# Order of TensorE's matmuls in the attention units of a macaron block: scores interleaved, turned output one unit sooner

### Which function is being tuned?

```python
x = L0_attn_x                                  # (16, 512, 128), 16 heads of 8
x = x + 0.5 * ffn(layernorm(x))                # ternary weights, 128 -> 512 -> 128, exact gelu
x = x + attn(layernorm(x))
x = x + 0.5 * ffn(layernorm(x))

# attn
scores = einsum('bhqd,bhkd->bhqk', q, k) * scale
attn = softmax(scores, axis=-1)
out = einsum('bhqk,bhkd->bhqd', attn, v)       # then the output projection, plus bo
```

### What does the change do?

In every unit that has both, the order is now shifted 0, score 1, score 0, shifted 1; before, it was shifted 0, shifted 1, score 0, score 1 except where the maxima are turned. The output of a group is turned one unit sooner, in a unit in which maxima are turned too; there the maxima are turned behind the second shifted matmul rather than first, the output behind them, and then the half block follows. The order of `ring` is changed with it, and so is the order of the exponentials and of the copy of the maxima on ScalarE.

```diff
-PV_AT, O_OUT, TURN_O = (5, 7, 9, 11), 12, 14
+PV_AT, O_OUT, TURN_O = (5, 7, 9, 11), 12, 13
...
+        def turned_at(k):
+
+            g, rest = divmod(k - LEAD - TURN_O, UNITS_OF_GROUP)
+            return g if g >= 0 and rest == 0 else None
+
         ring, place = [], {}
         for k in range(UNITS + LEAD):
             v, ago = divmod(k - TURN, UNITS_OF_PAIR)
-            if ago == 0 and 0 <= v < LAST_PAIR:
-                ring.append(("max", v))
-            if k >= LEAD:
-                ring += [("scores", k - LEAD, s) for s in range(2)]
+            largest = [("max", v)] if ago == 0 and 0 <= v < LAST_PAIR else []
+            scores = [("scores", k - LEAD, s) for s in range(2)] if k >= LEAD else []
+            ring += largest + scores if turned_at(k) is None else scores + largest
...
-            g, rest = divmod(k - LEAD - TURN_O, UNITS_OF_GROUP)
-            if rest == 0 and g >= 0:
-                taken.append(("turned", g))
+            if turned_at(k) is not None:
+                taken.append(("turned", turned_at(k)))
...
-                apart = ago == 0 and v >= 0
-                if apart:
+                turned, turns_max = turned_at(k), ago == 0 and v >= 0
+                if turns_max and turned is None:
                     turn_max(v)
                 if u >= 0:
                     shifted(u, 0)
-                    if not apart:
-                        shifted(u, 1)
-                score(k, (1, 0) if apart else (0, 1))
-                if u >= 0 and apart:
+                    score(k, (1, 0))
                     shifted(u, 1)
+                else:
+                    score(k)
                 between(k)
+                if turned is not None:
+                    if turns_max:
+                        turn_max(v)
+                    turn_o_between(turned)
                 g, at = divmod(u - PV_AT[0], UNITS_OF_GROUP)
                 for n, step in enumerate(PV_AT):
                     if g >= 0 and at + PV_AT[0] in (step, step + 1):
                         weighted(g, n, at + PV_AT[0] - step, 2)
-                g, rest = divmod(u - TURN_O, UNITS_OF_GROUP)
-                if g >= 0 and rest == 0:
-                    turn_o_between(g)
```

### What did one profiled run look like?

The page is one execution under the profiler, slowest core; times in us unless marked ns, Lnnn a source line. Parts: engine busy times, 40 slices in busy tenths (PEclk is TensorE's granted clock), DMA queues, the critical chain, the costliest instruction groups (busy, mean ns, idle before and its releaser), DMA issues.

```text
span 148.4 us, 2995 instructions; the slowest of 8 cores (147.4 to 148.4 us)
## 1 busy us (share of the span) xinstructions
PE 139.7 (94%) x1056; PEld 78.4 (53%) x1056; DVE 107.5 (72%) x180; ACT 106.4 (72%) x208; POOL 49.4 (33%) x83
## 2 busy tenths in 40 slices
PE   4989999999999999999999999999999999799990
PEld 4979996555553434444344344444444352278790
DVE  0973539987999998998998988998997226436501
ACT  4079438699798897897897787897897878751350
POOL 7929991895873443041011011011011003202300
PEclk9999999999999999999999999999999999999999
DMA  4920000122233123222122110000000000000011
GB/s 146 233 100 0 4 12 4 35 53 55 78 90 80 50 51 81 73 71 76 39 71 71 43 39 2 2 4 2 2 0 7 2 0 2 0 4 2 0 71 71
DMA packets 4407, 6.41 MB, mean 43 GB/s; under 512 B 1096, under 2 KB 1704, under 8 KB 4392
## 3 DMA queue, kind: packets, MB, share of 16 engines
q1 hardware_dynamic: 4392, 6.22, 15.7%
HBM read 1.78 MB, written 0.52 MB: 16 GB/s over the span
## 4 chain that ended last, share of the span: by engine, by line
PE 85%; ACT 6%; DVE 4%; issue 2%; POOL 1%; DVEq 0%; POOLq 0%; ACTq 0%
PE shared L859 24%; PE st_bank L840 19%; PE s_pair L809 10%; PE st_bank L708 6%; PE shared L737 5%; PE st_bank L714 3%; PE s_pair L869 3%; PE shared L708 2%; PE s_pair L681 2%; PE st_bank L829 2%; PE st_bank L673 1%; PE s_pair L686 1%; ACT probs L476 1%; DVE stats L519 1%; ACT xn L405 1%
## 5 line engine op out<-in xcount | busy, mean ns | idle before, releaser
L616 DVE TENSOR_REDUCE row_max<-s_pair 128x2 f32<-128x1024 f32 x64 | 77.1, 1225 | 7.8 <-PE s_pair L809 7.0
L476 ACT ACTIVATE probs<-st_bank 128x512 f32<-128x512 f32 x122 | 65.7, 596 | 13.1 <-PE st_bank L840 11.6
L859 PE MATMUL shared<-probs,v_aug 128*32 128x256 f32 (+1 forms) x456 | 39.4, 417 | 0.5 <-ACT m_turned L484 0.2
L840 PE MATMUL st_bank<-q_rows,k_rows 64*128 64x512 f32 x122 | 36.8, 489 | 0.4 <-ACT probs L476 0.3
L809 PE MATMUL s_pair<-k_rows,q_rows 64*128 64x512 f32 x128 | 32.4, 428 | 0.2 <-DVE k_rows L562 0.2
L840 PEld LDWEIGHTS st_bank<-q_rows,k_rows 64*128 64x128 f32 x122 | 14.8, 183 | 21.2 <-ACT probs L476 13.4
L358 POOL CAST m_stage<-row_max 128x8 fp32r<-128x8 f32 x16 | 3.0, 189 | 59.0 <-DVE row_max L616 59.0
L859 PEld LDWEIGHTS shared<-probs,v_aug 128*32 128x32 f32 x456 | 9.2, 107 | 18.7 <-ACT probs L476 9.7
L809 PEld LDWEIGHTS s_pair<-k_rows,q_rows 64*128 64x128 f32 x128 | 13.9, 185 | 3.3 <-issue 1.3
L399 ACT ACTIVATE h<-s_pair,const 128x512 f32<-128x512 f32 x16 | 9.8, 692 | 6.3 <-PE s_pair L686 4.0
L297 POOL TENSOR_TENSOR rstd<-var_eps,minus_half 128x4 f32<-128x4 f32 x6 | 6.1, 1019 | 20.6 <-DVE var_eps L529 20.6
(11 more groups left out here) (120 smaller groups left out, 150.8 us busy)
## 6 DMA issues: line engine op xcount, KB each, us to landing
q_rows<-q_parts SPq DMA_DIRECT2D x28, 64.0 KB, 2.0
k_rows<-k_parts SPq DMA_DIRECT2D x28, 64.0 KB, 2.0
const<-in_consts SPq DMA_DIRECT2D x1, 640.0 KB, 7.1
res<-in_x SPq DMA_DIRECT2D x2, 256.0 KB, 2.9
h<-in_w SPq DMA_DIRECT2D x2, 256.0 KB, 5.7
out<-res SPq DMA_DIRECT2D x2, 256.0 KB, 2.1
q_rows<-m_turned SPq DMA_DIRECT2D x16, 8.0 KB
const<-in_consts SPq DMA_DIRECT2D x1, 72.0 KB, 5.6
```

The costliest lines, as they stand in the source:

```text
L476: e.activation(probs[:, v % PROB_SLOTS, kt, s, :], ring_bank(n)[:, :], ACT.Exp, scale=SCALE)\
L616: e.tensor_reduce(row_max[:, v % 2, :, t], score_bank(n)[:, :, :], AX.X, ALU.max).then_inc(s_used, 1)
L840: e.matmul(ring_bank(n)[:, :], k_rows[rows, g, hh, kt * P:(kt + 1) * P], q_rows[rows, g, hh, :], start=True, stop=True).then_inc(bank_fill ...
L859: i = e.matmul(shared[VW * n:VW * n + VW, cols], v_aug[:, b, kt, GROUP * c + n, :], probs[:, slot, kt, s, cols], start=(kt == 0 and half = ...
```

### How long did it take before?

| | before |
|---|---|
| Time, median of 3 runs | 150.05 us |
| Time of the profiled execution | 150.14 us |
| Span of its slowest core | 148.4 us |
| Busy: TensorE, VectorE, ScalarE, GpSimd | 94%, 72%, 72%, 33% |
| Busy from 80 to 100 us: TensorE, VectorE, ScalarE | 19.81, 17.91, 16.20 us of 20 |
| Chain in a plain unit: shifted pair, score pair, half block | 0.43, 0.23, 0.57 us |
| Exponential, 122 of them, mean of one | 596 ns |
| Copies of q_parts and k_parts, issue to landing | 2.0 us |
| Granted clock of TensorE | 1.0 |

### Did it help?

Change in run time: -0.45%.

The changed kernel takes 149.52 us (median of 6 runs, 149.46 to 149.89), the kernel before beside it 150.1 us: a ratio of 0.9955, with a 95% interval of 0.9938 to 0.9972. The change makes the kernel 0.45% faster, about 0.6 us.

The account below looks back on a forecast made before the run. The prediction took TensorE's gapless chain in the attention stage as the bound. It summed 0.24 us per group over six groups to 1.4 us at most, kept a third (0.5 us): 150.05 - 0.5 = 149.5 us, range 148.7 to 150.6.

Parts of the forecast that it names:

- 1.4 us of possible gain: Units where maxima are turned and two units later: 0.24 us per group of heads, over six groups 1.4 us at most.
- kept a third of it: Of the 1.4 us at most, 0.5 us was kept as gain: 150.05 - 0.5 = 149.5 us.
- TensorE's chain: Attention stage: runs without gaps and bounds the kernel; a plain unit takes 0.43, 0.23 and 0.57 us, 1.23 together.
- The wait for VectorE: Two units after the turned maxima: scores behind the turned output show 0.30 instead of 0.23 us.
- no gain from the new order in plain units: Plain units: the same four matmuls run in another order, two by two on different rows, so no gain expected.
- 0.05 + 0.05 + 0.07 us: Unit turning maxima: second shifted matmul sticks out 0.05 us, half block waits 0.05, then shows 0.64 instead of 0.57.
- the turning of the maxima would cover the copy: Both turnings ahead of the half block: turning the largest values (0.21 us) covers its wait for the copied sums.
- a wait of about 0.1 us comes back: Head of the unit after the turned output: first score matmul waits about 0.1 us for the row maximum ending at 78.74.
- The other side: Maxima's copy behind two exponentials, 1.2 us later; transfer 1 us longer costs 0.5 us in six groups, about 152; slower 0.24.

### Why was the prediction right?

The forecast was 149.5 us, and 149.52 was measured. The total came out, but several terms of the sum did not, and they made up for each other. The forecast added up 1.4 us of possible gain and kept a third of it by judgment, which no row gave; that this third was so close is in part luck.

- **What bounds the kernel.** The prediction took TensorE's chain, with plain units of 0.43 us of shifted scores, 0.23 us of scores and 0.57 us of a half block, as the bound. That held: the changed kernel has the same three terms in its plain units, at a granted clock of 1.00 (the level of 2.4 GHz) from 40 to 100 us.
- **The main causes.** The attention stage on core 0, from the first half block to the turned output of the last group but one, became 0.49 us shorter. Two waits of TensorE went, one for VectorE's maximum and one for a late exponential of ScalarE, and one for ScalarE came at the end. Each group of heads (8 units) has one turned output; between them lie four regular intervals and a long one. The regular ones gave 0.35 us together (11.18 to 11.09 us each), the long one 0.47 us (11.60 to 11.13), and the rest of the stage took 0.33 us back.
- **The wait for VectorE, which the prediction had.** Before, the scores behind the turned output waited for VectorE to finish the maximum of the unit before (0.30 instead of 0.23 us on the chain, the unit 1.32 instead of 1.23 us). With VectorE's maximum halved in the kernel before, these scores took 0.23 us and the regular intervals 11.08 us, so this wait is the whole gain of a regular interval. In the changed kernel more work of TensorE lies between the two score pairs: the maxima's turning, the output's turning and the half block; halving the maximum there changed no interval. The prediction had this term at 0.07 us; it measured 0.09.
- **A term the prediction missed.** It expected no gain from the new order in plain units. But in the long interval one exponential starts 0.37 us behind its matmul, and the second shifted matmul of the next unit waits for its bank (0.71 us for the pair instead of 0.43). In the changed kernel the scores fill that wait: with the output turned sooner and the old order the interval takes 11.39 us, with the new order 11.13, so 0.26 us of its gain come from the interleaving. The other 0.21 us came with the earlier turning: 0.09 is the wait for VectorE again, and the rest fits the half block that waited about 0.16 us longer for ScalarE there.
- **Interleaving is no gain by itself.** Alone it made the kernel slower, 150.76 us (ratio 1.0046), and the earlier turning alone gave a ratio of 0.999 with 1 in its interval. In stage time the two alone are +0.64 and -0.17 us, both together -0.49. The new order puts the second shifted matmul behind scores that can be held up; behind the turned output they were, and the unit grew by 0.20 us. With VectorE's maximum halved the same order had regular intervals of 11.07 us instead of 11.36, and the 0.20 us were gone. The earlier turning takes the hold-up away too, and then the interleaving pays. In the kernel with the new order alone, the second shifted matmul started at 80.79 us, behind scores that waited until 80.48, although ScalarE had read out its bank by 80.02. The Trainium skill ("TensorE: Matmul & The Clock Gate", Part 3, The mechanism) says that matmuls start and end strictly in program order, while weight loads may be pulled ahead; the trace agrees on the order.
- **The unit with both turnings.** The prediction put 0.05 + 0.05 + 0.07 us there, for the second shifted matmul that sticks out, the half block's wait for the copied sums and its longer start, and expected a part of it, since the turning of the maxima would cover the copy. It did not: the copy ended at 77.30 us and the output's turning began at 77.45, while TensorE had the maxima's turning behind it at about 77.24 (77.03 + 0.21, an estimate). Nothing was gained: with the unit behind it, this unit takes 3.44 us, and 3.42 before. The wait for the copied sums moved from the half block to the turned output. That it is this copy, and not VectorE as the profile has it, was shown by halving VectorE's maximum: the turning still started 0.14 us behind the copy's end, and the intervals stayed.
- **A wait that did not come.** The prediction expected "a wait of about 0.1 us comes back" at the head of the next unit, for VectorE's maximum. In the changed kernel that maximum ended at 78.36 us (three in a row from 74.74, 3.62 us) and the scores started at 78.58; where scores did wait for it, they started about 0.15 us behind its end. Nor did the halved maximum shorten any interval. What came back lies ahead of the turned output and at the end of the stage.
- **The end of the stage.** It gave back 0.33 us, which the sum did not have: the first three shifted matmuls behind the last unit take 0.98 us and not 0.66, since TensorE gets there before ScalarE has freed a bank. I first blamed the transfer of the last maxima, as the profile does; with these maxima turned first, the transfer was issued 0.88 us sooner and the time stayed at 149.56 us. That it is ScalarE is read from the trace: the third matmul's weights are loaded 0.11 us behind the end of the exponential that frees its bank.
- **The other side** was a transfer of the maxima that comes late in six groups. It is issued at 78.41 us and needed at 81.11, where it was 77.62 and 81.35: 1.03 us less between them (the estimate was 1.2). But 2.70 us were enough, and no wait for a transfer shows on the chain of a regular group.

What stays open is why that one exponential starts 0.37 us late. It is the 69th of 128, on all eight cores and in all eight kernels that were traced (0.37 or 0.38 us), and the only one of the stage that starts over 0.2 us behind its matmul with ScalarE idle. A transfer of instructions on queue 14 begins 0.6 to 1.2 us behind it each time, but two others of the stage have no late exponential beside them.

### What carries over to other kernels?

On an engine that works in program order, an instruction that may wait should stand behind all that is ready. Moving one stream's instruction ahead of another's pays where the one that it passes would have waited (here 0.26 us), and costs where the one moved ahead waits itself (here 0.20 us a group); so look, unit by unit, at which stream waits before ordering them, and judge two reorderings together as well as apart. When a turning or another extra step is moved, see which gap it leaves: here one engine needed the time that it gave. Where two producers end close together (0.17 us here, VectorE's maximum and the copy), the releaser that the profile names can be the wrong one, and shortening one of them settles it.

### What was not expected of the hardware?

- The named releaser was not the one that held the engine twice: VectorE for the turned output (halving its work moved nothing), the transfer for the last shifted matmul (issuing it 0.88 us sooner moved nothing).
- One wait of about 0.1 us ahead of the scores cost a further 0.20 us in the interleaved order, since the second shifted matmul no longer ran beside another matmul on the other rows of the array: 0.42, 0.33, 0.20 and 0.57 us instead of 0.43, 0.23 and 0.57.
